# The residual of an eight-core conv and scan kernel as four row tiles, with a second output buffer and one semaphore per block

## The chip, the cores and the metric

The kernel runs on all 8 NeuronCores of one Trainium2 chip. Each core computes one image of a batch of eight; the cores exchange nothing. The metric is device time in microseconds of the slowest core. A core has five engines with instruction streams of their own (PE for matmuls, DVE, ACT, POOL, SP) and 16 DMA engines. DMAs are issued here by SP and by ACT, each with a queue of its own.

## The reference, cut to what matters

Two layers. The first is a bank of dilated convolutions and a linear attention; its output has rank 17, so the kernel keeps it in factored form: `u` (17 rows x 16384 pixels) and `gmat` (17 x 128), whose product is the layer's output, `x` below. The second layer is a selective scan over the 16384 pixels, then:

```python
    x = _mamba(x, W_in, conv_w, conv_b, W_x, W_dt, b_dt, A_log, D, W_out)
    ...
    x = jax.nn.silu(_group_norm(x, gn_gamma, gn_beta))
    return x + x_hsi
```

`x_hsi` is the output of the first layer: the residual. Everything is fp32.

## The kernel before, in words

Three phases, each a block of five instruction streams, with a barrier of all engines between two.

Phase A (`phase_a`) computes the first layer and leaves `un_dram` (the normalized `u`) and `gmat_dram` in DRAM.

Phase B (`phase_b`) is the scan. It runs over 32 chunks (NCH) of 512 pixels (CH), software-pipelined: the order of the work on each engine is written out by hand in one loop over `km` per engine. At the end of a chunk's work PE multiplies by `w_out` into a PSUM bank (`out_product`, L1031), ACT copies it into `o_sb` (`copy_out`, L838), DVE takes its statistics (`statistics`, L1156) and SP stores it to `o_dram` (`store_o`, L628). There is one `o_sb`, so the copy of chunk km waits for `o_stored` (the store of chunk km-1) and for `bn_done`. `phase_b` also prepares for phase C: `load_ahead` (L643, L648) reads seven of the eight blocks of 2048 pixels (CB) of `o_dram` back into the place of the scan's state `h`, as soon as PE and POOL have read the states for the last time, and then `u` into the place of `b_all`. SP takes these loads in the order in which they are written, and `load_ahead` stands ahead of `store_o(km - 2)` in its loop. POOL zeroes `gm`, and SP then loads `gmat` four times into it, at partitions 17 g and column group g. At its end SP waits for all these transfers, `o_stored` of all 32 stores among them.

Phase C (`phase_c`) needs the moments of the whole output. SP loads `gn` (gamma and beta, 1 KB) and the eighth block. DVE and PE reduce the moments over groups of channels, ACT takes a root, and DVE makes `scale` and `shift`, for which it waits for `gn` (L1310). Then eight blocks follow: ACT computes `Silu(scale * o + shift)` (L1259), PE the residual `gmat^T u` (L1279), DVE adds the two (L1320), and ACT issues the store of the sum (L1247). PE needs four matmuls of 512 pixels per block:

```python
                for g in range(GROUPS):
                    last = nc.tensor.matmul(res_ps[:, k % 2, CH * g:CH * g + CH], gm[:, g], u_t[0:KU * GROUPS, k],
                                            start=True, stop=True)
```

`u_t` holds four groups of 17 rows (KU), one per 512 pixels; every matmul reads all 68 rows, and `gm[:, g]` is zero outside the rows of group g. `res_ps` and `act_t` hold two blocks, `r_t` four.

Of the kernel before, what the change touches and what calls it, by code (L numbers as in the profile page):

```python
# [5 lines left out]
F32 = mybir.dt.float32  # L6
# [7 lines left out]
N = H * W  # L14

M = 16
CH = 512
# [27 lines left out]
NCB = N // CB  # L45
AHEAD_BLOCKS = 7
GROUPS = CB // CH

# [436 lines left out]

def phase_b(nc, t, w_xz, h, b_all, gm, un_dram, gmat_dram, o_dram, bc_dram, moments):

# [5 lines left out]
    with ExitStack() as ctx:  # L493
# [32 lines left out]
        y = sb("y", [128, 2, CH])  # L526
        o_sb = sb("o_sb", [128, CH])
        stats = sb("stats", [C, NCH, 6])
# [14 lines left out]
        w_zeroed = stage("w_zeroed")  # L543
        o_ahead, gm_zeroed, gm_in, u_ahead = stage("o_ahead"), stage("gm_zeroed"), stage("gm_in"), stage("u_ahead")
        un_in = [stage("un_in0"), stage("un_in1")]
# [14 lines left out]
        turned = [stage("turned0"), stage("turned1")]  # L560
        out_mm, o_copied, bn_done, o_stored = stage("out_mm"), stage("o_copied"), stage("bn_done"), stage("o_stored")
        marked = stage("marked")
# [21 lines left out]
        def _(sp):  # L584
# [39 lines left out]
            def store_o(km):  # L624
                if not 0 <= km < NCH:
                    return
                after(sp, "o_copied", km + 1)
                sp.dma_start(o_dram[:, km * CH:(km + 1) * CH], o_sb[:]).then_inc(o_stored, 16)  # L628

            def load_ahead(km):  # L630

                if km != NCH:
                    return
                per_block = S // NCB
                for k in range(AHEAD_BLOCKS):
                    for n in range(per_block * k, per_block * k + per_block):
                        if n in TURNED:
                            after(sp, "turn_mm0", NT * (NCH - 1) + TURNED.index(n) + 1)
                            after(sp, "turn_mm1", NT * (NCH - 1) + TURNED.index(n) + 1)
                        else:  # L640
                            after(sp, "hc_done", WS * (NCH - 1) + WEIGHED.index(n) + 1)
                    after(sp, "o_stored", 16 * ((k + 1) * CB // CH))
                    sp.dma_start(o_blocks(h)[:, k], o_dram[:, k * CB:(k + 1) * CB]).then_inc(o_ahead, 16)  # L643
                after(sp, "dbxp_done", len(ON_POOL) * NCH)
                for g in range(GROUPS):
                    u_of_group = un_dram[:, CH:CH + N].rearrange("k (j g n) -> k j g n", g=GROUPS, n=CH)[:, :, g]
                    for rows in (slice(0, 16), slice(16, KU)):
                        sp.dma_start(u_blocks(b_all)[KU * g + rows.start:KU * g + rows.stop], u_of_group[rows]  # L648
                                     ).then_inc(u_ahead, 16)

            after(sp, "gm_zeroed", 1)
            for g in range(GROUPS):
                sp.dma_start(gm[KU * g:KU * g + KU, g], gmat_dram).then_inc(gm_in, 16)
            after(sp, "consts", 1)
# [3 lines left out]
            for km in range(-3, NCH + 2):  # L658
                store_bc(km + 1)
                load_c(km, 1)  # L660
                load_c(km, 2)
                load_c(km + 1, 0)
                load_b(km + 1, 0)
                load_b(km + 1, 1)
                load_un(km + 3)
                load_ahead(km)
                store_o(km - 2)
                load_b(km + 1, 2)

            after(sp, "o_ahead", 16 * AHEAD_BLOCKS)  # L670
            after(sp, "u_ahead", 32 * GROUPS)
            after(sp, "gm_in", 16 * GROUPS)
            after(sp, "o_stored", 16 * NCH)
            after(sp, "bc_stored", 16 * NCH)
# [8 lines left out]
        def _(pool):  # L683
            pool.memset(gm[:], 0.0).then_inc(gm_zeroed, 1)  # L684
            pool.memset(ident[:], 0.0).then_inc(built, 1)
# [62 lines left out]
        def _(act):  # L748
# [83 lines left out]
            def copy_out(km):  # L832
                if not 0 <= km < NCH:
                    return
                after(act, "out_mm", km + 1)
                after(act, "o_stored", 16 * km)
                after(act, "bn_done", km)
                nc.scalar.activation(o_sb[:], p_ps[:, OUT_BANK], ACT.Copy).then_inc(o_copied, 1)  # L838

# [245 lines left out]
        def _(dve):  # L1085
# [66 lines left out]
            def statistics(km):  # L1152
                if not 0 <= km < NCH:
                    return
                after(dve, "o_copied", km + 1)
                nc.vector.bn_stats(stats[:, km], o_sb[:]).then_inc(bn_done, 1)  # L1156

# [43 lines left out]

def phase_c(nc, t, o_dram, h, b_all, gm, moments, out):

    with ExitStack() as ctx:
# [24 lines left out]
        rooted = sem("rooted")  # L1229
        o_in = [sem(f"o_in{k}") for k in range(NCB)]  # L1230
        silu_done = sem("silu_done")
# [5 lines left out]
        @block.sync  # L1237
        def _(sp):
            sp.dma_start(gn[:], t["gn"]).then_inc(gn_in, 16)
            for k in range(AHEAD_BLOCKS, NCB):  # L1240
                sp.dma_start(o_t[:, k], o_dram[:, k * CB:(k + 1) * CB]).then_inc(o_in[k], 16)

        @block.scalar
        def _(act):
# [7 lines left out]
            for k in range(NCB):  # L1252

                if k >= AHEAD_BLOCKS:
                    act.wait_ge(o_in[k], 16)

                if k >= 2:
                    act.wait_ge(added, k - 1)
                nc.scalar.activation(act_t[:, k % 2], o_t[:, k], ACT.Silu, bias=shift[:], scale=scale[:]  # L1259
                                     ).then_inc(silu_done, 1)  # L1260
                if k >= 1:
                    store(k - 1)
# [4 lines left out]
        @block.tensor  # L1267
        def _(pe):

            pe.wait_ge(step, STEPS_BEFORE_SHARE)  # L1270
            nc.tensor.matmul(res_ps[:, 1, 0:2], share[:], moments[:], start=True, stop=True).then_inc(share_mm, 1)  # L1271
            for k in range(NCB):

                if k == 1:
                    pe.wait_ge(step, STEPS_BEFORE_SHARE + 1)
                if k >= 2:
                    pe.wait_ge(added, k - 1)
                for g in range(GROUPS):
                    last = nc.tensor.matmul(res_ps[:, k % 2, CH * g:CH * g + CH], gm[:, g], u_t[0:KU * GROUPS, k],  # L1279
                                            start=True, stop=True)  # L1280
                last.then_inc(res_mm, 1)
# [46 lines left out]
def build(nc, t, out):  # L1328
# [5 lines left out]
    with nc.sbuf_tensor("moments", [C, 2], F32) as moments, nc.sbuf_tensor("w_xz", [KD, 2 * DI], F32) as w_xz:  # L1334
        phase_a(nc, t, uq, gmat_dram, un_dram, w_xz)
        with (nc.sbuf_tensor("h", [128, S, 2, CH], F32) as h,
              nc.sbuf_tensor("b_all", [128, BSLOTS, CG, CH], F32) as b_all,
              nc.sbuf_tensor("gm", [KU * GROUPS, GROUPS, C], F32) as gm):
            phase_b(nc, t, w_xz, h, b_all, gm, un_dram, gmat_dram, o_dram, bc_dram, moments)
            phase_c(nc, t, o_dram, h, b_all, gm, moments, out)  # L1340

# [43 lines left out]
```

## Time and profile before

| | us |
|---|---|
| time before, median of 3 runs | 1982.33 |
| lowest and highest | 1981.61, 1982.38 |
| profiled execution, own time | 1980.54 |
| its span, core 2 (the slowest) | 1978.3 |
| spans of the eight cores | 1974.4 to 1978.3 |

The profile is one execution, with times in us from the first instruction of a core. PE is the matmul, PEld the load of its weights; SPq and ACTq are DMA issues on the queues of SP and ACT. A matmul in fp32 leaves two records. "Idle before" is the time in which an engine stood still, with what ended it. The share of busy time is a mean over three phases with different limits: PE is busy 89% of the span, ACT 79%, DVE 76%, POOL 72%. Phase A ends near 330, phase B near 1914.7.

### The profile page before, as it was taken

The page shows a single profiled execution, that of the slowest core. Times are in us where ns is not written, and L with a number is a line of the kernel's source. Part 1 is how long each engine was busy: PE and PEld are TensorE (multiplying, and loading weights), DVE is VectorE, ACT ScalarE, POOL GpSimd, SP SyncE. Part 2 cuts the span into 40 slices and gives each one's busy share as a digit, 9 for nine tenths or more (in the row PEclk, how much of TensorE's full clock was granted, in tenths as well). Part 3 has the DMA queues.
Part 4 walks back from the last instruction along what each step waited for, and adds up shares of the span by engine and source line. Part 5 has one row for each costly group of instructions (what it writes and reads, how often), then busy time and mean ns, then how long its engine had stood idle before and what let it go on. Part 6 is the DMA issues. An engine that isn't in the chain of part 4 may idle for free. (4 is left out here: it accounts for less than half of the span.)

```text
span 1977.2 us, 29308 instructions; the slowest of 8 cores (1974.4 to 1978.3 us)
## 1 busy us (share of the span) xinstructions
PE 1766.0 (89%) x9255; PEld 985.4 (50%) x9255; DVE 1512.8 (77%) x1501; ACT 1559.2 (79%) x2875; POOL 1427.0 (72%) x631
## 2 busy tenths in 40 slices
PE   6999992699999999999999999999999899999878
PEld 2433431255555555555555555555555555555543
DVE  1121213599999999999999999999999999999933
ACT  1232322699999999999999999999999999999962
POOL 2000000699999999999999989899999999999910
PEclk9999996599999999999999999999999999999985
DMA  7000011433333333333333333333333333333263
GB/s 193 5 5 5 5 25 38 157 100 106 106 106 106 108 111 121 106 106 106 112 110 106 116 106 106 106 106 107 107 113 113 121 106 108 120 102 117 81 189 153
DMA packets 50843, 198.75 MB, mean 101 GB/s; under 512 B 9307, under 2 KB 14387, under 8 KB 35332
## 3 DMA queue, kind: packets, MB, share of 16 engines
q1 hardware_dynamic: 47184, 187.29, 30.2%
q10 hardware_dynamic: 3508, 9.59, 1.3%
q8 instruction: 77, 1.26, 0.3%
q14 instruction: 74, 0.61, 0.1%
HBM read 175.70 MB, written 21.15 MB: 100 GB/s over the span
## 5 line engine op out<-in xcount | busy, mean ns | idle before, releaser
L700 POOL TENSOR_TENSOR dbx_p<-dtx,b_all 128x1024 f32<-128x1024 f32 x384 | 895.4, 2362 | 30.4 <-DVE h L1140 22.8
L1140 DVE TENSOR_TENSOR_SCAN h<-d_a,h,dbx_p 128x512 f32<-128x512 f32 x744 | 901.7, 1263 | 8.7 <-ACT d_a L812 5.8
L812 ACT ACTIVATE d_a<-dt,a_neg 128x512 f32<-128x512 f32 x1024 | 704.8, 695 | 67.2 <-DVE h L1140 58.1
L828 ACT ACTIVATE hct<-p_ps,c_t 128x256 f32<-128x256 f32 x1280 | 528.7, 471 | 6.7 <-PE p_ps L1006 3.0
L714 POOL TENSOR_TENSOR hc<-h,c_all 128x1024 f32<-128x1024 f32 x192 | 452.0, 2371 | 95.0 <-DVE h L1140 91.1
L1006 PE MATMUL p_ps<-ident,h 128*128 128x128 f32 x2560 | 377.8, 279 | 67.1 <-ACT hct L828 65.2
L1006 PEld LDWEIGHTS p_ps<-ident,h 128*128 128x128 f32 x2560 | 292.5, 141 | 279.9 <-ACT hct L828 152.6
L993 PE MATMUL y_ps<-hc,ident 128*128 128x512 f32 x768 | 388.9, 631 | 0.0
L1018 PE MATMUL y_ps<-ident,hct 128*128 128x128 f32 x2560 | 324.3, 273 | 1.1 <-ACT hct L828 1.1
L1140 DVE TENSOR_TENSOR_SCAN h<-d_a,h,dbx_v 128x512 f32<-128x512 f32 x248 | 302.4, 1261 | 18.4 <-ACT d_a L812 18.4
L1018 PEld LDWEIGHTS y_ps<-ident,hct 128*128 128x128 f32 x2560 | 289.2, 141 | 38.1 <-issue 34.5
L684 POOL MEMSET gm<- 68x512 f32 x1 | 0.5, 521 | 316.5 <-POOLq L55 316.5
L298 PE MATMUL conv_ps<-image,w_taps 128*32 128x512 f32 x1440 | 222.5, 595 | 0.0
L993 PEld LDWEIGHTS y_ps<-hc,ident 128*128 128x128 f32 x768 | 137.1, 199 | 151.7 <-issue 150.5
L395 DVE RECIPROCAL k_inv<-k_nrm 128x4 f32<-128x4 f32 x32 | 5.7, 178 | 231.2 <-ACT k_nrm L247 231.2
L1118 DVE TENSOR_TENSOR dbx_v<-dtx,b_ps 128x1024 f32<-128x1024 f32 x128 | 152.9, 1194 | 24.0 <-PE b_ps L975 24.0
L975 PE MATMUL b_ps<-low_bc,spread 16*128 16x512 f32 x256 | 145.5, 648 | 10.4 <-DVE dbx_v L1118 10.4
L298 PEld LDWEIGHTS conv_ps<-image,w_taps 128*32 128x32 f32 x1440 | 63.6, 109 | 127.5 <-issue 126.8
L258 ACT ACTIVATE s_sb<-s_ps 1x512 f32<-1x512 f32 x32 | 18.8, 587 | 117.8 <-PE s_ps L312 117.8
L923 PE MATMUL p_ps<-un,w_xz 49*128 49x512 f32 x128 | 43.8, 765 | 73.0 <-ACT zs L776 43.9
L1150 DVE TENSOR_TENSOR y<-y_ps,zs 128x1024 f32<-128x1024 f32 x32 | 39.1, 1223 | 87.9 <-PE y_ps L993 87.9
L724 POOL TENSOR_TENSOR dtx<-dt,xc 128x1024 f32<-128x1024 f32 x32 | 75.7, 2365 | 21.2 <-ACT dt L803 21.2
(130 smaller groups left out, 1356.4 us busy)
## 6 DMA issues: line engine op xcount, KB each, us to landing
b_all<-bc_dram SPq DMA_DIRECT2D x96, 1024.0 KB, 6.2
c_all<-bc_dram SPq DMA_DIRECT2D x96, 512.0 KB, 4.1
image<-in_x SPq DMA_DIRECT2D x4, 2048.0 KB, 18.2
o_dram<-o_sb SPq DMA_DIRECT2D x32, 256.0 KB, 3.8
h<-o_dram SPq DMA_DIRECT2D x8, 1024.0 KB, 7.6
out<-r_t ACTq DMA_DIRECT2D x8, 1024.0 KB, 3.9
un<-un_dram SPq DMA_DIRECT2D x128, 32.0 KB
un<-un_dram SPq DMA_DIRECT2D x128, 2.0 KB
```

Source lines behind the costliest of these rows:

```text
L298: return nc.tensor.matmul(conv_ps[BR * (i + 1):BR * (i + 2), p], w_taps[:, i, n, :], image[:, y1:y1 + ROWS, x1:x1 + W], start=False, stop= ...
L700: nc.gpsimd.tensor_tensor(dbx_p[:, i % POOL_SLOTS], dtx[:, km % 2], b_all[:, at % BSLOTS, i % CG].unsqueeze(1).broadcast_to([128, 2, CH]), ...
L714: nc.gpsimd.tensor_tensor(hc[:, run % HC], h[:, n], c_all[:, at % CSLOTS, i % CW].unsqueeze(1).broadcast_to([128, 2, CH]), ALU.mult).then_ ...
L724: nc.gpsimd.tensor_tensor(dtx[:, km % 2], dt[:, km % 2], xc[:, km % XB], ALU.mult).then_inc(dtx_done, 1)
L812: nc.scalar.activation(d_a[:, run % DA], dt[:, km % 2, half], ACT.Exp, scale=a_neg[:, half, n:n + 1]).then_inc(a_done, 1)
L828: last = nc.scalar.activation(hct[:, run % TURN_SLOTS, 2 * i + j], p_ps[:, TURN_BANK[i], 256 * j:256 * j + 256], ACT.Identity, scale=c_t[: ...
L975: nc.tensor.matmul(b_ps[:, run % BPS], spread[32:48, ON_DVE.index(n)], low_bc[32:48, km % 2], start=True, stop=True).then_inc(b_mm, 1)
L993: last = nc.tensor.matmul(y_ps[:, half], ident[:], hc[:, run % HC, half], start=False, stop=(n == Y_ORDER[-1]))
L1006: last = nc.tensor.transpose(p_ps[:, TURN_BANK[i], 256 * j + 128 * half:256 * j + 128 * half + 128], h[:, n, half, c0:c0 + 128], ident[:])
L1018: last = nc.tensor.matmul(y_ps[:, half, 128 * j:128 * j + 128], hct[:, (NT * km + ti) % TURN_SLOTS, j, 128 * half:128 * half + 128], ident ...
L1118: nc.vector.tensor_tensor(dbx_v[:, i % DVE_SLOTS], dtx[:, km % 2], b_ps[:, run % BPS].unsqueeze(1).broadcast_to([128, 2, CH]), ALU.mult).t ...
L1140: nc.vector.tensor_tensor_scan(h[:, n, half], d_a[:, run % DA], dbx, zero_col[:] if km == 0 else h[:, n, half, CH - 1:CH], ALU.mult, ALU.a ...
```

## The change

The four groups of `u_t` and of `gm` now lie at partitions 0, 32, 64 and 96. Each matmul reads the 17 rows of its group alone, and so uses row groups of PE that the other three don't use; `gm` needs no zeros. `o_sb` holds two chunks, with a semaphore `o_stored` for each; the copy of chunk km waits for the store of chunk km-2. `load_ahead` issues `u` first and then the seven blocks of `o_dram`, and stands behind `store_o` in SP's loop. Each block has a semaphore `o_in[k]`, which ACT waits for in phase C; PE waits there for `u_in`; SP no longer waits for these at the end of phase B, and waits for `o_stored` only in phase C, ahead of the eighth block.

```diff
-        o_sb = sb("o_sb", [128, CH])
...
-                sp.dma_start(o_dram[:, km * CH:(km + 1) * CH], o_sb[:]).then_inc(o_stored, 16)
+                sp.dma_start(o_dram[:, km * CH:(km + 1) * CH], o_sb[:, km % 2]).then_inc(o_stored[km % 2], 16)
...
+                after(sp, "dbxp_done", len(ON_POOL) * NCH)
+                for g in range(GROUPS):
+                    u_of_group = un_dram[:, CH:CH + N].rearrange("k (j g n) -> k j g n", g=GROUPS, n=CH)[:, :, g]
+                    for rows in (slice(0, 16), slice(16, KU)):
+                        sp.dma_start(u_blocks(b_all)[32 * g + rows.start:32 * g + rows.stop], u_of_group[rows]
+                                     ).then_inc(u_in, 16)
...
-                    after(sp, "o_stored", 16 * ((k + 1) * CB // CH))
-                    sp.dma_start(o_blocks(h)[:, k], o_dram[:, k * CB:(k + 1) * CB]).then_inc(o_ahead, 16)
...
+                    for p in range(2):
+                        sp.wait_ge(o_stored[p], 8 * ((k + 1) * CB // CH))
+                    sp.dma_start(o_blocks(h)[:, k], o_dram[:, k * CB:(k + 1) * CB]).then_inc(o_in[k], 16)
...
-                sp.dma_start(gm[KU * g:KU * g + KU, g], gmat_dram).then_inc(gm_in, 16)
+                sp.dma_start(gm[32 * g:32 * g + KU], gmat_dram).then_inc(gm_in, 16)
...
+                store_o(km - 2)
                 load_ahead(km)
-                store_o(km - 2)
                 load_b(km + 1, 2)
 
-            after(sp, "o_ahead", 16 * AHEAD_BLOCKS)
-            after(sp, "u_ahead", 32 * GROUPS)
             after(sp, "gm_in", 16 * GROUPS)
-            after(sp, "o_stored", 16 * NCH)
...
-            pool.memset(gm[:], 0.0).then_inc(gm_zeroed, 1)
...
                 after(act, "out_mm", km + 1)
-                after(act, "o_stored", 16 * km)
-                after(act, "bn_done", km)
-                nc.scalar.activation(o_sb[:], p_ps[:, OUT_BANK], ACT.Copy).then_inc(o_copied, 1)
+                if km > 1:
+                    act.wait_ge(o_stored[km % 2], 16 * (km // 2))
+                after(act, "bn_done", km - 1)
+                nc.scalar.activation(o_sb[:, km % 2], p_ps[:, OUT_BANK], ACT.Copy).then_inc(o_copied, 1)
...
             sp.dma_start(gn[:], t["gn"]).then_inc(gn_in, 16)
+            for p in range(2):
+                sp.wait_ge(o_stored[p], 8 * NCH)
             for k in range(AHEAD_BLOCKS, NCB):
...
-                if k >= AHEAD_BLOCKS:
-                    act.wait_ge(o_in[k], 16)
+                act.wait_ge(o_in[k], 16)
...
+            pe.wait_ge(u_in, 32 * GROUPS)
...
-                    last = nc.tensor.matmul(res_ps[:, k % 2, CH * g:CH * g + CH], gm[:, g], u_t[0:KU * GROUPS, k],
+                    last = nc.tensor.matmul(res_ps[:, k % 2, CH * g:CH * g + CH], gm[32 * g:32 * g + KU],
+                                            u_t[32 * g:32 * g + KU, k],
                                             start=True, stop=True)
```

SP's queue moves at one place, from its last broadcast loads of phase B to phase C. Before:

```order
L613 DMA c_all<-bc_dram 128x1024 [waits B_hc_done] x2
L628 DMA o_dram<-o_sb 128x512 [waits B_o_copied]
L643 DMA h<-o_dram 128x2048 [waits B_turn_mm1,B_turn_mm0,B_o_stored]
...
L643 DMA h<-o_dram 128x2048 [waits B_turn_mm1,B_o_stored,B_turn_mm0,B_hc_done]
L648 DMA b_all<-un_dram 16x8x512 [waits B_dbxp_done]
...
L628 DMA o_dram<-o_sb 128x512 [waits B_o_copied] x2
L493 UNCONDITIONAL_BRANCH [waits B_b_in0,B_un_in1,B_b_in1,B_un_in0,B_b_in2,B_bc_stored,B_c_in0,B_o_stored,B_c_in1,B_gm_in,B_c_in2,B_u_ahead,B_o_ahead]
L1237 UNCONDITIONAL_BRANCH [waits barrier_Pool_Activation_PE_DVE_SP_release]
L1239 DMA gn<-in_gn 128x2
L1241 DMA h<-o_dram 128x2048
```

And after the change (`h<-o_dram` are the blocks of the output, `b_all<-un_dram` the groups of `u`):

```order
L613 DMA c_all<-bc_dram 128x1024 [waits B_hc_done] x2
L628 DMA o_dram<-o_sb 128x512 [waits B_o_copied] x2
L639 DMA b_all<-un_dram 16x8x512 [waits B_dbxp_done]
...
L650 DMA h<-o_dram 128x2048 [waits B_turn_mm1,o_stored0,B_turn_mm0,o_stored1]
...
L650 DMA h<-o_dram 128x2048 [waits o_stored0,B_turn_mm1,o_stored1,B_turn_mm0,B_hc_done]
L628 DMA o_dram<-o_sb 128x512 [waits B_o_copied]
L494 UNCONDITIONAL_BRANCH [waits B_b_in1,B_b_in2,B_b_in0,B_c_in0,B_un_in1,B_c_in1,B_un_in0,B_c_in2,B_bc_stored,B_gm_in]
L1233 UNCONDITIONAL_BRANCH [waits barrier_Pool_Activation_PE_DVE_SP_release]
L1235 DMA gn<-in_gn 128x2
L1239 DMA h<-o_dram 128x2048 [waits o_stored1,o_stored0]
```

The store of the last chunk but one has moved ahead of the seven loads of `h` and the eight of `b_all`, the eight have moved ahead of the seven, and the branch that ends the phase waits for none of them.

## Rows read from the trace of the kernel before

**Rows 1.** Head of the page.
```profile
span 1978.3 us, 29308 instructions; the slowest of 8 cores (1974.4 to 1978.3 us)
```

**Rows 2.** The chain that ended last, in order of time: start us, us, what.
```profile
1916.75 54.84 PE res_ps L1279 x64
```

**Rows 3.** Busy time of each engine in a stretch of phase C.
```profile
core 2: us, PE busy (x) PEld busy (x) DVE busy (x) ACT busy (x) POOL busy (x), PEclk, DMA share, GB/s
1943.00:1950.00 7.00, 7.00 (x9) 2.70 (x8) 2.29 (x1) 2.09 (x1) 0.00 (x0) 0.50 0.38 157
```

**Rows 4.** Timeline of all engines from the last output product.
```profile
1906.00 1.96 PE L1031 MATMUL p_ps<-y,w_out 128*128 128x512 f32 x4 [1.41 <-DVE y L1150]
1911.51 0.60 ACT L838 ACTIVATE o_sb<-p_ps 128x512 f32<-128x512 f32 x1 [7.93 <-issue]
...
1914.74 0.34 SPq L1239 DMA_DIRECT2D gn<-in_gn  x1
...
1918.03 0.16 DVE L1310 RECIPROCAL m<-g_std 128x1 f32<-128x1 f32 x1 [0.62 <-DMA gn<-in_gn]
...
1919.05 4.08 ACT L1259 ACTIVATE act_t<-h,shift,scale 128x2048 f32<-128x2048 f32 x2
1923.92 2.29 DVE L1320 TENSOR_TENSOR r_t<-act_t,res_ps 128x2048 f32<-128x2048 f32 x1 [5.04 <-PE res_ps L1279]
1926.24 0.38 ACTq L1247 DMA_DIRECT2D out<-r_t  x1
1926.67 2.09 ACT L1259 ACTIVATE act_t<-h,shift,scale 128x2048 f32<-128x2048 f32 x1 [3.54 <-DVE r_t L1320]
```

**Rows 5.** Timeline of SP, end of phase B, from short stretches.
```profile
1852.21 0.43 SPq L628 DMA_DIRECT2D o_dram<-o_sb  x1
...
1872.41 0.32 SPq L643 DMA_DIRECT2D h<-o_dram  x1
...
1893.50 0.32 SPq L643 DMA_DIRECT2D h<-o_dram  x1
...
1900.33 0.49 SPq L628 DMA_DIRECT2D o_dram<-o_sb  x1
```

**Rows 6.** Issue to landing: the 32 stores of o_sb, then the 8 of the result.
```profile
DMA to landing us min/median/max: 2.0/4.0/11.1
...
DMA to landing us min/median/max: 3.8/3.9/3.9
```

**Rows 7.** Timeline of PE: phase A, then two rows of phase B.
```profile
101.66 0.61 PE L298 MATMUL conv_ps<-image,w_taps 128*32 128x512 f32 x3
...
1043.41 1.13 PE L966 MATMUL p_ps<-low_bc,w_dt 32*128 32x512 f32 x4
...
1049.33 1.12 PE L975 MATMUL b_ps<-low_bc,spread 16*128 16x512 f32 x2
```

**Rows 8.** Groups by line, PEld: busy us, mean ns, idle before.
```profile
L1279 PEld LDWEIGHTS res_ps<-b_all,gm 68*128 68x128 f32 x64 | 21.4, 337 | 32.0 <-issue 32.0
```

**Rows 9.** DMA in stretches (columns as in rows 3; the last two are the DMA's).
```profile
1874.80:1880.60 5.80, 4.92 (x30) 3.23 (x28) 5.80 (x6) 5.39 (x12) 5.80 (x3) 1.00 0.94 362
1885.20:1911.00 25.80, 20.74 (x110) 13.36 (x108) 7.13 (x7) 15.72 (x29) 2.44 (x2) 0.99 0.95 257
1889.00:1900.00 11.00, 10.39 (x70) 7.90 (x69) 2.10 (x3) 8.68 (x18) 2.34 (x1) 1.00 1.02 325
1917.00:1920.20 3.20, 3.20 (x5) 1.13 (x5) 1.09 (x7) 2.73 (x3) 0.00 (x0) 0.50 0.93 325
1927.00:1930.00 3.00, 3.00 (x5) 1.34 (x4) 0.00 (x0) 1.76 (x1) 0.00 (x0) 0.50 0.85 350
```

**Rows 10.** Timeline of ACT: the copy of the last chunk but one.
```profile
1887.80 0.59 ACT L838 ACTIVATE o_sb<-p_ps 128x512 f32<-128x512 f32 x1
```

**Rows 11.** Timeline, start of phase B.
```profile
330.76 0.52 POOL L684 MEMSET gm<- 68x512 f32 x1 [317.74 <-POOLq L55]
...
338.56 0.18 DVE L1098 TENSOR_SCALAR dbx_v<-dbx_v 128x32 f32<-128x32 f32 x1 [5.85 <-issue]
```

More of the change, by code:

```diff
@@ L46 @@
 AHEAD_BLOCKS = 7
+AHEAD_AT = NCH
 GROUPS = CB // CH
@@ L483, in slot_user_before, with phase_b @@
     return (i - slots, 0) if i >= slots else (max(k for k in range(len(states)) if k % slots == i % slots), 1)
-def phase_b(nc, t, w_xz, h, b_all, gm, un_dram, gmat_dram, o_dram, bc_dram, moments):
+def phase_b(nc, t, w_xz, h, b_all, gm, o_sb, o_stored, o_in, u_in, un_dram, gmat_dram, o_dram, bc_dram, moments):
     with ExitStack() as ctx:
@@ L543, in phase_b @@
         w_zeroed = stage("w_zeroed")
-        o_ahead, gm_zeroed, gm_in, u_ahead = stage("o_ahead"), stage("gm_zeroed"), stage("gm_in"), stage("u_ahead")
+        gm_in = stage("gm_in")
         un_in = [stage("un_in0"), stage("un_in1")]
@@ L560, in phase_b @@
         turned = [stage("turned0"), stage("turned1")]
-        out_mm, o_copied, bn_done, o_stored = stage("out_mm"), stage("o_copied"), stage("bn_done"), stage("o_stored")
+        out_mm, o_copied, bn_done = stage("out_mm"), stage("o_copied"), stage("bn_done")
         marked = stage("marked")
@@ L627, in store_o @@
                 after(sp, "o_copied", km + 1)
-                sp.dma_start(o_dram[:, km * CH:(km + 1) * CH], o_sb[:]).then_inc(o_stored, 16)
+                sp.dma_start(o_dram[:, km * CH:(km + 1) * CH], o_sb[:, km % 2]).then_inc(o_stored[km % 2], 16)
             def load_ahead(km):
-                if km != NCH:
+                if km != AHEAD_AT:
                     return
                 per_block = S // NCB
+                after(sp, "dbxp_done", len(ON_POOL) * NCH)
[4 more added lines that the diff above has]
+                                     ).then_inc(u_in, 16)
                 for k in range(AHEAD_BLOCKS):
@@ L641, in load_ahead @@
                             after(sp, "hc_done", WS * (NCH - 1) + WEIGHED.index(n) + 1)
-                    after(sp, "o_stored", 16 * ((k + 1) * CB // CH))
-                    sp.dma_start(o_blocks(h)[:, k], o_dram[:, k * CB:(k + 1) * CB]).then_inc(o_ahead, 16)
[L644 to L651, printed above, removed]
+                    for p in range(2):
+                        sp.wait_ge(o_stored[p], 8 * ((k + 1) * CB // CH))
+                    sp.dma_start(o_blocks(h)[:, k], o_dram[:, k * CB:(k + 1) * CB]).then_inc(o_in[k], 16)
             for g in range(GROUPS):
-                sp.dma_start(gm[KU * g:KU * g + KU, g], gmat_dram).then_inc(gm_in, 16)
+                sp.dma_start(gm[32 * g:32 * g + KU], gmat_dram).then_inc(gm_in, 16)
             after(sp, "consts", 1)
@@ L1155, in statistics @@
                 after(dve, "o_copied", km + 1)
-                nc.vector.bn_stats(stats[:, km], o_sb[:]).then_inc(bn_done, 1)
+                nc.vector.bn_stats(stats[:, km], o_sb[:, km % 2]).then_inc(bn_done, 1)
             for km in range(-1, NCH + 2):
@@ L1199, in _, with phase_c @@
             nc.vector.bn_aggr(moments[:], stats[:].rearrange("c k s -> c (k s)")).then_inc(marked, 1)
-def phase_c(nc, t, o_dram, h, b_all, gm, moments, out):
+def phase_c(nc, t, o_dram, h, b_all, gm, o_stored, o_in, u_in, moments, out):
     with ExitStack() as ctx:
@@ L1229, in phase_c @@
         rooted = sem("rooted")
-        o_in = [sem(f"o_in{k}") for k in range(NCB)]
         silu_done = sem("silu_done")
@@ L1337, in build @@
               nc.sbuf_tensor("b_all", [128, BSLOTS, CG, CH], F32) as b_all,
-              nc.sbuf_tensor("gm", [KU * GROUPS, GROUPS, C], F32) as gm):
-            phase_b(nc, t, w_xz, h, b_all, gm, un_dram, gmat_dram, o_dram, bc_dram, moments)
-            phase_c(nc, t, o_dram, h, b_all, gm, moments, out)
+              nc.sbuf_tensor("gm", [128, C], F32) as gm,
+              nc.sbuf_tensor("o_sb", [128, 2, CH], F32) as o_sb,
+              nc.semaphore("u_in") as u_in, ExitStack() as ctx):
+            o_stored = [ctx.enter_context(nc.semaphore(f"o_stored{p}")) for p in range(2)]
+            o_in = [ctx.enter_context(nc.semaphore(f"o_in{k}")) for k in range(NCB)]
+            phase_b(nc, t, w_xz, h, b_all, gm, o_sb, o_stored, o_in, u_in, un_dram, gmat_dram, o_dram, bc_dram, moments)
+            phase_c(nc, t, o_dram, h, b_all, gm, o_stored, o_in, u_in, moments, out)
 def kernel(x, **w):
```

## The prediction

> **What bounds the kernel now.** I read the head of the profile's page, then the chain of waits that ended last, then the last 70 us engine by engine. The change touches the end of phase B and all of phase C; they take the last 4% of a span of 1978.3 us [rows 1].
>
> In the chain the reader is to see its one long entry: 54.84 us of the residual's matmuls, 64 records, from the start of phase C to its last addition [rows 2]. One record follows another after 54.84 / 64 = 0.857 us, and two records make one fp32 matmul, so a block of four matmuls takes 8 x 0.857 = 6.86 us. The granted clock of that stretch is 0.50, the 1.2 GHz level, with PE busy throughout, ACT 2.09 us of 7 and DVE 2.29 of 7 [rows 3]. The addition waits for PE each time (5.04 us before the first) [rows 4], the store waits for the addition. So phase C is bound by PE, and eight blocks of it are worth 55 us.
>
> The end of phase B has a second, smaller stall. The last output matmul ends at 1907.96, but ACT's copy into o_sb starts at 1911.51, after 7.93 us idle [rows 4]. ACT waits there for the store of the chunk before: issued at 1900.33 [rows 5], and the slowest store landed 11.1 us after its issue [rows 6], at 1911.4. It stood in SP's queue behind the o and u loads issued just ahead of it. That row also says how SP's queue works: what is issued later lands after what was issued before.
>
> **The change part by part.**
>
> *Row tiles.* Before, each of the four matmuls read all 68 rows (the other groups' weights were zeros); now each has 17 rows in a row group of its own. Nothing in phase C shows such tiles, but phase B does. There two matmuls of 32 rows, at partitions 0 and 64, take 1.13 us for four records; one matmul alone takes 1.12 us for two; and two of 128 rows, one after the other, 1.96 us for four [rows 4, 7]. Two row tiles thus run for the price of one. In phase A three column tiles run together, three records of 512 columns in 0.61 us [rows 7]. Four row tiles lie between one matmul's 2 x 0.857 = 1.71 us a block (all side by side) and 6.86 us (none). I take 1.71 us plus 0.34 us for the first weight load [rows 8], 2.05 us, as nothing in the rows speaks against four. The granted clock I leave at 0.50; at 1.00 PE's block would halve, which the next paragraph's work hides either way.
>
> *What is late next in phase C.* ACT does one Silu and one store issue per block. From one store issue to the end of the next Silu it takes 1926.67 + 2.09 - 1926.24 = 2.52 us [rows 4]. DVE's addition takes 2.29 us [rows 4]. PE starts block k+2 when addition k is done and runs beside addition k+1: 2.05 us under 2.29. A 1,048,576 B store keeps the 16 DMA engines fully busy for about 0.85 x 3.0 = 2.55 us [rows 9]. So ACT and the DMA engines are level. I take 2.65 us a block, 0.1 us over the larger, since two chains at the same pace wait for each other now and then. The bounds are 2.52 us (ACT alone) and, if sustained stores go no faster than the sustained loads of 325 GB/s [rows 9], 1.0486 MB / 325 GB/s = 3.23 us. The nearest row is the store's own, so I stay near it.
>
> The Trainium skill (HBM Reference, Specifications) says that the two cores of a memory domain share its bandwidth, about 358 GB/s each when both stream. By that a store would take 2.93 us and eight of them 2.2 us more than my sum.
>
> *o_sb held twice.* The copy of chunk 31 now waits for the store of chunk 29, issued 1852.21 [rows 5] and long landed, so it starts at about 1908.05: 3.46 us earlier. The statistics and the barrier follow it, so phase C starts at 1914.74 - 3.46 = 1911.3. SP's last wait on o_stored goes too; the barrier waits for DVE's statistics of the same copy as well, so I count nothing more for it.
>
> *The loads moved on SP's queue.* This is the cost of the change. Before, seven o loads were issued from 1872.41 to 1893.50, then eight u loads, then the store of chunk 30 [rows 5]. Now that store comes first, and it waits for ACT's copy of 1887.80, which ends at 1888.39 [rows 10]; SP is held there, and behind it stand the u loads and then all o loads. At 1874.80 to 1880.60 two o loads would have moved; that time is lost. The queue now holds, in order:
> - u loads, issued from 1888.9. First data about 2.4 us after issue (1872.41 against the first busy stretch from 1874.8) [rows 5, 9]: 1891.3. Their length: 1885.20 to 1911.00 is 25.8 us at a share of 0.95, 24.5 us of full DMA; five o loads at 0.94 x 5.8 / 2 = 2.73 us and a chunk's store, a quarter of 2.55 us, lie in it [rows 9]; 10.2 us are left. End 1901.5. (At the loads' 325 GB/s their 1.1 MB would take 3.4 us; that is the low end.)
> - seven o loads between 2.73 us and 0.93 x 3.2 = 2.98 us [rows 9]; I take 2.85: 20.0 us. End 1921.5.
> - the store of chunk 31, 0.7 us: 1922.2.
> - gn, issued by SP at the start of phase C: 0.5 us for its landing: 1922.7.
>
> gn is 1 KB, but the scale and shift of every Silu need it. Before, it was issued at 1914.74 into an empty queue, and DVE waited 0.62 us for it, to 1918.03; the first Silu started 1.02 us later [rows 4]. Now the first Silu starts at 1923.7, 4.65 us later than before, although phase C itself starts 3.46 us earlier. PE, with its first two blocks done by 1917, waits as well. The last o load (block 7) now also waits for both o_stored: before, it moved by 1920.20, 5.5 us after phase C began [rows 4, 9], so now by about 1929, and block 7's Silu comes at 1923.7 + 17. Covered.
>
> *At no cost.* The memset of gm is gone from POOL (0.52 us at 330.76), and SP's first loads of phase B, which waited for it, start earlier; but DVE stands still until 338.56 [rows 11] for weights on ACT's queue, which no edit touches. At most 0.5 us to gain, none to lose; I take 0. The o_in and u_in waits name loads that land before gn, by queue order. Inside the loop the copy's waits are now for a store of two chunks ago, which landed long before.
>
> *The sum.* First Silu at 1923.7. Silu 2.09 + addition 2.29 + gaps: first store issued at +4.5; in the profiled execution data follow 0.8 us after issue (1926.24; the burst from 1927) [rows 4, 9], so +5.3. Eight stores of 2.65 = 21.2: +26.5. From the last byte to landing 3.9 - 0.8 - 2.55 = 0.5 us [rows 6], and 0.4 to the end of the span (PE's chain to 1971.6, addition 2.29, store 3.9, span 1978.3) [rows 1, 2, 4, 6]: 1.0. End at 1923.7 + 27.5 = 1951.2, 27.1 us less than 1978.3. The profiled execution took 1980.54 us, so 1953.4; the median of the three runs, 1982.33, is 1.8 us above it. Forecast 1955.2 us. About 0.2% (4 us) is what a measurement of this kernel can tell from no change.
>
> **The rivals.**
>
> *gn is not held up.* If a later small load passes the o loads, phase C's setup runs as before, 4.31 us from its start (1914.74 to 1919.05), so the first Silu is at 1915.6 and the end near 1944.1 with 1 us for o loads beside the stores: 1948.1 us. Against it: the store that took 11.1 us [rows 6]. For it: that was another kind of transfer. 12%.
>
> *Stores at the loads' rate.* Eight times 0.58 us more: 1959.8 us. For it: all eight cores store without pause now, before at a share of 0.38 [rows 3]. Against: every store of the profiled execution landed after 3.8 to 3.9 us [rows 6], with no sign of a neighbour. 14%.
>
> *Only two tiles side by side.* 3.43 us a block. PE's block 2 starts after addition 0 at 1928.1 and ends at 1931.9, block 7 five times 3.43 us later at 1949.0; addition, store and end 6.6 us: 1955.7, so 1959.7 us. 7%.
>
> *No tiles side by side.* PE's six blocks after 1928.1 take 6.86 each: 1969.3, end 1975.9, so 1979.9 us, no change that can be told. The edit would then not do what it says. Against it stand the tiles of phase B [rows 7]. 4%.
>
> *Slower: tiles in series with their weight loads bare.* Before, each 0.337 us weight load ran under the matmul ahead of it [rows 8]. If a row tile lets neither another matmul nor a load run beside it, a block takes 8 x (0.857 + 0.337) = 9.55 us; eight from 1913.1 (1911.3 and the 1.8 us that PE's first block came after the phase's start) end at 1989.5, and the kernel at 1996.1, so 2000.1 us. It decides from 7.3 us a block up, where late gn and slow PE together pass the old end. Against it: four records in 1.13 us leave no room for bare loads [rows 7]. 3%.
>
> **How the numbers follow.** The forecast's own case has 60%: 1953 to 1960 us with the bounds on o loads and pace, 1948 with the u loads' low end. The range 1947 to 1963 takes in early gn, slow stores and two tiles; beyond it lie 7% of rivals and the tails of my case. Only the serial case falls within 0.2% (4%), only the bare loads over it (3%): faster 0.93, same 0.04, slower 0.03.
>
> **What would show it.** In the changed kernel's profile: the four matmuls of a block starting together, PE near 2 us a block; ACT's copy of chunk 31 directly after the last output matmul; DVE's reciprocal waiting for gn until about 1922.7 and the first Silu 1 us behind; additions 2.5 to 2.8 us apart; a DMA share near 1 from 1891 to 1922 and again from 1929. The forecast is wrong if gn lands by 1916, if additions are over 3 us apart, or if they wait for PE.

## The result, and the profile after

The changed kernel takes 1956.95 us (median), beside 1982.36 us for the kernel before in the same comparison: a ratio of 0.9867, 95% interval [0.9848, 0.9886], so 25.4 us less. The forecast of 1955.2 us was 1.8 us low, and the measured time lies inside its range. In some executions the cores of a die show a lower granted clock and the time is longer: 1956.95 is a median with one of these in it (1956.76 without), and the times further down are medians without them, up to 1.9 us under those that the expectations quote.

The head of the page of the changed kernel, and its chain of waits. Rows 1 and 2 are the ones to lay beside it.

```profile
span 1955.0 us, 29317 instructions; the slowest of 8 cores (1949.9 to 1955.0 us)
...
DMA 1%; ACT 1%; DVE 1%; ACTq 0%; issue 0%; DVEq 0%
DMA gn<-in_gn 1%; ACT act_t L1256 1%; DVE r_t L1319 0%; ACTq L1245 0%; DVE shift L1312 0%; DVE scale L1310 0%; DVE m L1309 0%; DVE m L1311 0%; ACTq L1255 0%; DVEq L1307 0%; DVEq L1316 0%
```

The residual's matmuls, 54.84 us of the chain in [rows 2], are gone from it. At its head stands a transfer of 1 KB, gn. The chain stops at the last addition; what the stores do after it is in the DMA rows below.

The timeline of the changed kernel from the end of phase B on, all engines (start us, us, engine, line, operation, and in brackets the idle time before and what ended it).

```profile
1888.91 0.32 SPq L628 DMA_DIRECT2D o_dram<-o_sb  x1
...
1889.27 5.26 SPq L639 DMA_DIRECT2D b_all<-un_dram  x8
...
1895.08 3.44 SPq L650 DMA_DIRECT2D h<-o_dram  x7
...
1906.50 1.95 PE L1028 MATMUL p_ps<-y,w_out 128*128 128x512 f32 x4 [1.41 <-DVE y L1147]
...
1908.49 0.60 ACT L835 ACTIVATE o_sb<-p_ps 128x512 f32<-128x512 f32 x1 [4.41 <-PE p_ps L1028]
...
1911.16 0.34 SPq L1235 DMA_DIRECT2D gn<-in_gn  x1
...
1912.89 2.99 PE L1277 MATMUL res_ps<-b_all,gm 17*128 17x512 f32 x16
...
1924.01 0.16 DVE L1309 RECIPROCAL m<-g_std 128x1 f32<-128x1 f32 x1 [10.39 <-DMA gn<-in_gn]
...
1924.90 4.08 ACT L1256 ACTIVATE act_t<-h,shift,scale 128x2048 f32<-128x2048 f32 x2 [9.65 <-DVE shift L1312]
1927.08 4.49 DVE L1319 TENSOR_TENSOR r_t<-act_t,res_ps 128x2048 f32<-128x2048 f32 x2 [2.22 <-ACT act_t L1256]
1929.40 0.38 ACTq L1245 DMA_DIRECT2D out<-r_t  x1
...
1934.35 4.29 PE L1277 MATMUL res_ps<-b_all,gm 17*128 17x512 f32 x16 [0.64 <-DVE r_t L1319]
...
1941.78 4.49 DVE L1319 TENSOR_TENSOR r_t<-act_t,res_ps 128x2048 f32<-128x2048 f32 x2 [0.40 <-ACT act_t L1256]
```

Four things to see. PE does two blocks in 4.29 us, 2.15 us each, and it now waits for DVE (0.64 us); in [rows 4] DVE waited for it. ACT's copy at 1908.49 follows the output product (1906.50 + 1.95) at once, where 3.5 us lay between them in [rows 4]. The reciprocal then stands 10.39 us for gn. And the last two additions end at 1941.78 + 4.49 = 1946.27, 8.7 us before the end of the span.

How long gn and the eight result stores of the changed kernel took from issue to landing (least, median, most); [rows 6] had 3.8, 3.9 and 3.9 us for the stores.

```profile
DMA to landing us min/median/max: 12.7/12.7/12.7
...
DMA to landing us min/median/max: 4.1/6.3/8.2
```

The stores queue up behind each other. Stretches of the changed kernel, the first from the end of phase B and the others from phase C (busy us of each engine, and at the end the granted clock, the DMA share and GB/s), show on what:

```profile
1872.00:1889.00 17.00, 14.43 (x88) 10.60 (x87) 16.05 (x15) 14.92 (x31) 13.62 (x6) 0.98 0.01 1
...
1916.00:1921.00 5.00, 0.00 (x0) 0.00 (x0) 0.00 (x0) 0.00 (x0) 0.00 (x0) 0.50 1.00 315
1921.00:1926.00 5.00, 0.00 (x0) 0.00 (x0) 0.75 (x4) 1.10 (x1) 0.00 (x0) 0.50 0.22 79
...
1934.00:1938.00 4.00, 3.54 (x16) 1.03 (x16) 3.60 (x3) 3.30 (x3) 0.00 (x0) 0.50 1.05 365
1938.00:1942.00 4.00, 3.29 (x16) 1.04 (x16) 3.60 (x3) 3.30 (x3) 0.00 (x0) 0.50 1.01 354
1942.00:1946.00 4.00, 1.53 (x8) 0.00 (x0) 4.00 (x2) 1.95 (x1) 0.00 (x0) 0.50 1.02 344
1946.00:1950.00 4.00, 0.00 (x0) 0.00 (x0) 0.27 (x1) 0.00 (x0) 0.00 (x0) 0.50 1.02 350
1950.00:1954.00 4.00, 0.00 (x0) 0.00 (x0) 0.00 (x0) 0.00 (x0) 0.00 (x0) 0.50 0.83 295
```

From 1872 to 1889 the DMA engines all but stand still: SP waits with the store of chunk 30, and all loads stand behind it (before, the first o load went out at 1872.41 [rows 5]). From 1916 to 1921 no engine works, and the DMA engines are full with o loads: everybody waits for gn behind them. From 1934 on they are full again, with stores, at 344 to 365 GB/s. At 350 a block of 1.0486 MB takes 3.0 us, while the additions come 2.45 us apart (1941.78 - 1927.08 over six). So the stores set the end: the first one's data start 0.8 us after its issue, at 1930.2, and with the share of the last stretch they end near 1953.4; 23.2 us for eight is 2.9 us each.

### The profile page after: what moved, and what is told of

Read it like the earlier page. It is cut to its first block and busy times, and to the rows that moved or that the text cites. A ratio compares the mean times of both kernels' runs of the same rounds, so it can differ in the third digit from the quotient of the medians.

```text
span 1955.0 us, 29317 instructions; the slowest of 8 cores (1949.9 to 1955.0 us)
## 1 busy us (share of the span) xinstructions
PE 1729.7 (88%) x9255; PEld 968.5 (50%) x9255; DVE 1512.6 (77%) x1501; ACT 1559.1 (80%) x2875; POOL 1426.8 (73%) x630
```

## The experiments

All times are medians; "ratio" is to the kernel before, timed on the same chip in the same comparison (1981.6 to 1982.9 us there).

| kernel | us | ratio, 95% interval |
| --- | --- | --- |
| change, less the tiles | 1977.66 | 0.9978 [0.9967, 0.9988] |
| before, and the tiles alone | 1953.78 | 0.9853 [0.9839, 0.9867] |
| the same again | 1952.01 | 0.9849 [0.9834, 0.9863] |
| change, again, beside the row above | 1955.61 | 0.9869 [0.9854, 0.9883] |
| change, gn on ACT's queue | 1954.93 | 0.9860 [0.9846, 0.9874] |
| change, loads first on SP | 1946.00 | 0.9844 [0.9794, 0.9894] |
| change, loads first, gn on ACT's queue | 1946.47 | 0.9815 [0.9801, 0.9829] |
| change, loads first, one o_sb | 1951.88 | 0.9843 [0.9829, 0.9857] |
| change, all loads waited for at phase B's end | 1959.52 | 0.9881 [0.9865, 0.9897] |
| change, half of each result block stored | 1950.47 | 0.9835 [0.9821, 0.9849] |

**The tiles alone.** The kernel before with this edit, without the memset of `gm`, and nothing else:

```diff
-                sp.dma_start(gm[KU * g:KU * g + KU, g], gmat_dram).then_inc(gm_in, 16)
+                sp.dma_start(gm[32 * g:32 * g + KU], gmat_dram).then_inc(gm_in, 16)
...
-                        sp.dma_start(u_blocks(b_all)[KU * g + rows.start:KU * g + rows.stop], u_of_group[rows]
+                        sp.dma_start(u_blocks(b_all)[32 * g + rows.start:32 * g + rows.stop], u_of_group[rows]
...
-                    last = nc.tensor.matmul(res_ps[:, k % 2, CH * g:CH * g + CH], gm[:, g], u_t[0:KU * GROUPS, k],
+                    last = nc.tensor.matmul(res_ps[:, k % 2, CH * g:CH * g + CH], gm[32 * g:32 * g + KU],
+                                            u_t[32 * g:32 * g + KU, k],
```

> The kernel before with the row tiles alone: one o_sb, the old waits, the o loads ahead of the u loads and of the store on SP's queue. My theory (the gain is the row tiles'; the rest of the change gives 3.5 us at the copy and takes back about 5 by holding gn behind the loads): phase C starts near 1914.7 as before, gn lands by 1918, first Silu near 1919, first store's data near 1924.2, eight stores at 2.93 us as in the changed kernel's profile, end of the span 1948 to 1949, time near 1951 us, that is 5 to 6 us under the changed kernel's 1957. Rival (second o_sb and separate waits are part of the gain): 1957 us or more.

It took 1953.78 us, about midway between the two. Its cores run apart more than those of the change: ACT's copy of chunk 31 still waits for the store before it, and the first Silu starts between 1909.5 us on core 4 and 1924.2 on core 7; in the change all eight start it between 1919.8 and 1924.9. That makes this run the one that shows what the stores share. Stretches of two neighbouring cores, 0 and 1, of this kernel (columns as above):

```profile
core 0: us, PE busy (x) PEld busy (x) DVE busy (x) ACT busy (x) POOL busy (x), PEclk, DMA share, GB/s
...
1924.00:1928.00 4.00, 3.31 (x16) 0.89 (x16) 3.65 (x3) 3.35 (x3) 0.00 (x0) 0.50 1.01 422
1927.50:1930.50 3.00, 2.35 (x15) 0.76 (x16) 2.65 (x3) 2.48 (x2) 0.00 (x0) 0.50 0.99 410
...
1936.00:1940.00 4.00, 0.00 (x0) 0.00 (x0) 1.29 (x1) 0.00 (x0) 0.00 (x0) 0.50 1.01 352
...
1944.00:1946.00 2.00, 0.00 (x0) 0.00 (x0) 0.00 (x0) 0.00 (x0) 0.00 (x0) 0.50 0.00 0
...
core 1: us, PE busy (x) PEld busy (x) DVE busy (x) ACT busy (x) POOL busy (x), PEclk, DMA share, GB/s
...
1924.00:1928.00 4.00, 1.74 (x8) 0.52 (x8) 4.00 (x2) 3.15 (x2) 0.00 (x0) 0.50 0.24 98
1927.50:1930.50 3.00, 2.90 (x13) 0.51 (x8) 2.61 (x2) 2.90 (x2) 0.00 (x0) 0.50 0.98 404
...
1936.00:1940.00 4.00, 3.89 (x16) 1.00 (x16) 3.65 (x2) 3.50 (x2) 0.00 (x0) 0.50 1.03 350
...
1944.00:1946.00 2.00, 0.00 (x0) 0.00 (x0) 0.00 (x0) 0.00 (x0) 0.00 (x0) 0.50 1.01 426
```

While core 1 moves little, core 0 stores at 422 GB/s. From 1936 to 1940, with both storing, each has about 350. When core 0 is done, core 1 goes up to 426. The fall to 350 doesn't come at once: core 1's stores begin at 1927, and from 1927.5 to 1930.5 the two still move 410 and 404 GB/s; the runs don't show what sets this delay of some 4 us. (Each core's times run from its own first instruction; that rates fall and rise on both cores within about 1 us says that the two clocks agree.) The share reads 1.0 at 350 GB/s as at 426. Cores 2 and 3 do the same in the same stretches (426 beside 125; 358 beside 346; 434 beside 8), and core 4 stores at 416 from 1920 to 1924, while its neighbour 5 is at 35. A store of 1.0486 MB thus takes 2.5 us alone and, in a longer stream, 3.0 us beside the neighbour's. The Trainium skill (HBM Reference, Specifications) has both figures: about 358 GB/s for each core of a memory domain when both stream, and about 425 for one alone. Both agree with these rows, but for the first 4 us of two streams.

**The change without the tiles.** The three hunks above, undone in the changed kernel (with the memset of gm).

> The changed kernel without the row tiles (gm zeroed, 68 rows per matmul); o_sb twice, order and waits as changed. My theory: the first Silu stays near 1925, PE then takes six blocks of 6.83 us from the first addition at 1929.4: last block 1970.4, end of the span near 1977, time near 1979 us, within 0.2% of before. Rival (queue and buffers carry a good part of the 25 us): 1970 us or less.

It took 1977.66 us, by the theory. Rows of PE, ACT's first Silu and one addition of this kernel:

```profile
1912.27 13.30 PE L1279 MATMUL res_ps<-b_all,gm 68*128 68x512 f32 x16
...
1922.06 4.08 ACT L1258 ACTIVATE act_t<-h,shift,scale 128x2048 f32<-128x2048 f32 x2 [7.37 <-DVE shift L1313]
...
1933.89 2.29 DVE L1320 TENSOR_TENSOR r_t<-act_t,res_ps 128x2048 f32<-128x2048 f32 x1 [5.16 <-PE res_ps L1279]
```

Two blocks cost 13.30 us again, and the additions, 6.82 us apart, wait for PE as in [rows 4]. Here the other edits do gain 4 to 5 us: PE's first block starts at 1912.27 instead of 1916.75 [rows 2], since matmuls don't need gn, and the late gn hides behind PE.

**The change and the tiles alone, side by side.** The two kernels timed again on one chip, as the first two comparisons were made apart.

> The changed kernel itself, timed beside the kernel with the row tiles alone on one chip. So far, in separate comparisons, it took 1956.95 us and the tiles alone 1953.78. Theory (the second o_sb and the readers' own waits bring phase C's work no sooner, since the u loads ahead of the o loads and gn behind them take back all of it): 1955.5 to 1957.5 us here, 1.5 to 4 us over the tiles alone. Rival (the rest of the change is worth its 3.46 us of the copy): below the tiles alone by 2 us or more.

> The kernel before with the four row tiles alone, timed again beside the whole change. Theory: 1953 to 1955 us, 1.5 to 4 us under the whole change. Rival: 1957 us or more, over the whole change.

1955.61 us (1954.99 to 1956.28) for the change and 1952.01 (1951.21 to 1953.97 over all runs) for the tiles alone: single runs don't overlap, though the intervals of the two ratios do at their ends. The order is the theory's. With tiles, the other edits together cost 3.6 us. The next runs tell which of them.

**gn on ACT's queue.** In the changed kernel:

```diff
-            sp.dma_start(gn[:], t["gn"]).then_inc(gn_in, 16)
...
+            act.dma_start(gn[:], t["gn"]).then_inc(gn_in, 16)
             act.wait_ge(step, STEPS_BEFORE_ROOT)
```

> The changed kernel with gn issued by ACT at the start of phase C instead of by SP. My theory (gn is late because it stands behind 7 MB on SP's own queue): gn lands 3 to 5 us after 1911.2, first Silu near 1916.5, stores from 1921.5 share the DMA engines with the rest of the loads and the eighth block; the DMA engines then have 26.4 us of work from 1922 on: end of the span near 1949.5, time near 1951.5 us. Rival (gn is late because all 16 DMA engines are full, whichever queue it is on): gn at 1922 or later, time 1957 us as changed.

Neither side was met: 1954.93 us. On a queue of its own gn still took 7.6 us to land; in the row of this kernel the reciprocal waits half as long as before the edit.

```profile
1920.63 0.16 DVE L1309 RECIPROCAL m<-g_std 128x1 f32<-128x1 f32 x1 [5.26 <-DMA gn<-in_gn]
...
1939.20 2.29 DVE L1319 TENSOR_TENSOR r_t<-act_t,res_ps 128x2048 f32<-128x2048 f32 x1 [0.79 <-DMA out<-r_t]
```

So both hold it up: the place in SP's queue, and the o loads that keep the DMA engines full, whichever queue gn is on. The first Silu came 3.4 us sooner (1921.52), but the end only 0.7 to 1.8 us (against 1955.61 or 1956.76), no more than two comparisons of one kernel differ by: the second row shows an addition that waits for a store to free its buffer. The stores had become the bound by then.

**The loads first.** In the changed kernel, SP's order of before: o loads, then u loads, then the store of chunk 30.

```diff
-                store_o(km - 2)
                 load_ahead(km)
+                store_o(km - 2)
```

and within `load_ahead` the loop over the u groups moves behind the o loads.

> The changed kernel with the order of before on SP's queue: seven o loads, then u, then the store of the last chunk but one; tiles, two o_sb and separate waits stay. My theory: o loads start at 1872 again, all loads have landed by 1911, gn lands near 1914.5, first Silu near 1916, stores from 1921, eight at 2.93 us: end of the span 1945.5 to 1947, time near 1948 us, 9 us under the changed kernel. Rival (the order on the queue costs nothing, the late first Silu has another cause): 1957 us.

1946.0 us, 2 us under the theory's time; of the five runs behind it four lie between 1945.4 and 1947.9, and one of 1973.0 widens the interval of the ratio. The rows of the o loads, the copy, gn, the reciprocal and the first Silus of this kernel:

```profile
1871.99 21.34 SPq L644 DMA_DIRECT2D h<-o_dram  x7
...
1907.52 0.60 ACT L835 ACTIVATE o_sb<-p_ps 128x512 f32<-128x512 f32 x1 [4.42 <-PE p_ps L1028]
...
1910.19 0.35 SPq L1235 DMA_DIRECT2D gn<-in_gn  x1
...
1913.28 0.16 DVE L1309 RECIPROCAL m<-g_std 128x1 f32<-128x1 f32 x1 [0.63 <-DMA gn<-in_gn]
...
1914.29 4.08 ACT L1256 ACTIVATE act_t<-h,shift,scale 128x2048 f32<-128x2048 f32 x2
```

The o loads go out 23 us sooner than in the change (1871.99 for 1895.08), the copy is as early, and gn lands after 3.0 us. The Silu comes 10.6 us sooner than in the change, the end 10.9 us sooner (span 1944.1). So the order on SP's queue costs the change 9.6 to 10.8 us (against 1955.61 or 1956.76), more than its second o_sb gains. The edit undoes two moves at once, the store ahead of the loads and u ahead of o; what each costs by itself is not shown.

**The loads first, and gn on ACT's queue.** Both edits above.

> The changed kernel with o loads, u loads and then the store of chunk 30 on SP's queue, and gn issued by ACT at the start of phase C. With the loads first, gn landed 3.0 us after its issue and the time was 1947.9 us. Theory (both the place behind the loads in SP's queue and the full DMA engines hold gn up; with the loads first both are nearly gone): gn lands about 2 us after its issue, the first Silu comes up to 1 us earlier, the time is 1946.9 to 1948 us. Rival (the queue alone holds gn up): gn lands at once on either queue and the time is the same 1947.9. Rival (what gn still waits for is worth more, since the late first Silu of the slowest core sets the end): 1945 us or less.

1946.47 us, no more apart from the kernel before it (1946.0) than two comparisons of one kernel are. gn took 2.9 us, and the reciprocal no longer waits for it (0.42 us, for ACT's root): with the loads out of its way, its queue does not matter.

**The loads first, one o_sb.** The copy waits for the store of the chunk before:

```diff
                 if km > 1:
                     act.wait_ge(o_stored[km % 2], 16 * (km // 2))
-                after(act, "bn_done", km - 1)
+                if km > 0:
+                    act.wait_ge(o_stored[(km - 1) % 2], 16 * ((km - 1) // 2 + 1))
+                after(act, "bn_done", km)
```

> The changed kernel with the loads first on SP's queue (1947.9 us), but the copy of each chunk waits for the store of the chunk before, as with one o_sb. Theory (the second o_sb takes away the stall of 3.46 us in front of phase C, and with the loads first nothing else takes its place): the copy of chunk 31 starts about 1911 instead of 1907.5, the first Silu about 3.5 us later, 1951 to 1951.8 us. Rival (something else, such as the u loads or gn, holds phase C up as long anyway): 1948 to 1949 us.

1951.88 us, as the theory had it, 5.4 over the kernel with both buffers and gn on ACT's queue in the same comparison, and 5.9 over the loads first alone in another. The copy's row in this kernel:

```profile
1913.43 0.60 ACT L837 ACTIVATE o_sb<-p_ps 128x512 f32<-128x512 f32 x1 [9.37 <-DMA o_dram<-o_sb]
```

9.37 us idle instead of 4.42: the stall is 4.95 us here, and all of it reaches the end. The second o_sb is worth 5 to 6 us, once gn is not late.

**The waits back at the end of phase B.** In the changed kernel:

```diff
+            for k in range(AHEAD_BLOCKS):
+                sp.wait_ge(o_in[k], 16)
+            sp.wait_ge(u_in, 32 * GROUPS)
+            for p in range(2):
+                sp.wait_ge(o_stored[p], 8 * NCH)
             after(sp, "gm_in", 16 * GROUPS)
```

> The changed kernel, but SP waits at the end of phase B for all loads of the o and u blocks and for the chunk stores, so that the barrier stands behind them, as in the kernel before. Theory (the late gn already held phase C up about as long as this wait does, so leaving the waits to the readers bought little): the loads land at about 1922.7, the barrier follows, gn then has an empty queue, the reciprocal comes 3.3 us after phase C's start at about 1926, the first Silu at about 1927 instead of 1924.9, and the time is 1958.5 to 1960 us, against 1957.0. Rival (the DMA engines' total work sets the end whatever the first Silu does): 1957 us, no difference. Rival (the readers' own waits carry the gain of phase C's start): 1963 us or more.

1959.52 us, as the theory had it. Phase C began at 1924.91, gn came within 2.8 us, and the first Silu started at 1929.21, 4.3 us later than in the change (1927 was expected). The readers' own waits are worth 2.8 us against the first figure of the change (1956.76) and 3.9 against the second (1955.61), where the intervals of the ratios overlap; the late gn had eaten the rest of the 13.7 us (1924.91 - 1911.16) by which they let phase C begin sooner.

**Half of each result block stored.** In the changed kernel; the second half of every block of the output is left out.

```diff
-                act.dma_start(out[0, :, k * CB:k * CB + CB], r_t[:, k % CBUF]).then_inc(stored[k % CBUF], 16)
+                act.dma_start(out[0, :, k * CB:k * CB + CB // 2], r_t[:, k % CBUF, 0:CB // 2]).then_inc(stored[k % CBUF], 16)
```

> The changed kernel, but of each result block only the first half of the columns is stored; the other half of the output is left out. Theory (the eight stores, 2.93 us each without a pause, end 7 us after the last addition and set the end): with half the bytes a store takes about 1.5 us, each ends before the next addition, and the end comes about 3 us behind the last addition at 1946.3, so a span near 1949.5 instead of 1955.0 and 1951 to 1952 us. Rival (ACT's Silus and DVE's additions set the pace, the stores only follow): last addition and end unchanged but for a shorter last store, 1.3 us less, 1955.5 us. Rival (the stores also slow the additions by their buffers or by the memory they share): additions move under 2.4 us apart and the time is 1950 us or less.

1950.47 us, 0.5 us under the theory. The last additions of this kernel, and then one of its stretches:

```profile
1939.89 4.49 DVE L1319 TENSOR_TENSOR r_t<-act_t,res_ps 128x2048 f32<-128x2048 f32 x2 [0.40 <-ACT act_t L1256]
```

```profile
1938.00:1942.00 4.00, 3.53 (x16) 0.52 (x8) 3.60 (x2) 3.90 (x2) 0.00 (x0) 0.50 0.65 262
```

The additions keep their pace (2.44 us), the DMA engines have room, and the span ends at 1947.5, 3.1 us behind the last addition (1944.38) instead of 8.7. So in the change the store stream, not Silus and additions, sets the end: 5 to 6 us hang on it (against 1955.61 or 1956.76).

**Two tries at that stream,** on the kernel with the loads first and gn on ACT's queue: SP issues the stores in place of ACT; then also the first block in two halves.

```diff
-                if k >= 1:
-                    store(k - 1)
...
+            for k in range(NCB):
+                sp.wait_ge(added, k + 1)
+                sp.dma_start(out[0, :, k * CB:k * CB + CB], r_t[:, k % CBUF]).then_inc(stored[k % CBUF], 16)
```

```diff
+PIECES = [(0, 0, CB // 2), (0, CB // 2, CB // 2)] + [(k, 0, CB) for k in range(1, NCB)]
```

> The kernel with the loads first and gn on ACT's queue (1947.1 us), with the result stores issued by SP instead of ACT. ACT's Silus no longer wait behind a store that waits for the addition. Theory (the store stream of 2.93 us a block sets the end, and ACT's place in issuing only sets the additions' pace of 2.44 us under it): additions move to 2.3 us apart, the stores stay 2.93 us each, the time is 1946.5 to 1947.5 us. Rival (ACT's issues delay the stream): 1944 us or less.

> The kernel before this one (loads first, gn on ACT's queue, stores issued by SP), with the first result block worked in two halves (Silu, addition and store each of 1024 columns), the others as before. Theory (the end is the start of the store stream plus eight times 2.93 us): the first store starts half a Silu and half an addition sooner, 1.05 + 1.15 = 2.2 us, the stream has no gap after it, the end comes 2 us earlier, 1944.5 to 1945.5 us. Rival (the pace of Silus and additions, or the slowest core's start, sets the end): no gain, 1946.5 us or more.

1947.98 us (ratio 0.9834 [0.9814, 0.9853], to 1980.5 us for the kernel before) and 1947.69 us (0.9836 [0.9819, 0.9853]): no gain from either that can be told. The first was as the theory had it, within 0.5 us: the additions came 2.3 us apart, the stores, from 1926 on, at the same 342 to 363 GB/s. In the second my expectation was wrong. The first store was issued at 1917.68, but the first whole block's addition ended at 1921.77, so the DMA engines stood at a third of their share from 1920.8 to 1923.0, and the stream began its seven whole blocks only then, little sooner than with one whole first block. Here a stream that started earlier did not end earlier, as the next block was not there in time.

## Why the prediction came out as it did

The likeliest case happened, with two terms mis-sized, and luck with the median hid half of it. In the span the forecast was 1951.2 us, and the profiled execution had 1955.0: 3.8 us more. The prediction then took 1.8 us for the median's distance from the profiled execution, which this time was 0.2 us (1956.95 less 1956.76), and 2.2 us from span to time, which was 1.8; so 2.0 us of the miss are not seen in the forecast of 1955.2.

- **What bounded the kernel before:** right. Without the tiles PE sets the pace again, with them alone the time falls by 29 to 30 us.
- **Row tiles, 2.05 us a block:** measured 2.15 us at a granted clock of 0.50. All four run side by side: two would have taken 3.43 us. The first two blocks took 2.99 us together, starting while the clock was still granted in full.
- **o_sb twice, phase C at 1911.3:** measured 1911.16. With one o_sb the stall is back.
- **The loads on SP's queue:** the mechanism was right: gn lands behind the loads. The loads kept the DMA engines full until about 1922.2, as the sum had it, but gn landed at 1911.16 + 12.7 = 1923.9 instead of 1922.7: the 0.5 us for its landing behind them was 1.7, and that is 1.2 us of the miss. The first Silu, forecast at 1923.7, started at 1924.90.
- **Pace of phase C, 2.65 us a block: the step that failed.** I took ACT and the DMA engines as level and let one pace stand for both. There were two: additions 2.45 us apart, stores 2.9 us each, which adds 23.2 - 21.2 = 2.0 us to the sum. The burst that I read at 0.85 x 3.0 us [rows 9] moved 350 / 0.85 = 412 GB/s while it ran, the rate that the kernel with the tiles alone shows for a core that stores by itself, or beside its neighbour for the first 4 us; in the kernel before, a core stored for 2.6 us in every 6.9, too short to meet the fall. The other 0.6 us of the miss lie in the tail. The Trainium skill (HBM Reference, Specifications) has about 358 GB/s for each of two streaming cores; by that a store takes 2.93 us, and the trace agrees with its 2.9.
- **At no cost:** nothing in the runs speaks against it. The last o load was issued only at 1923.79, but landed 5.8 us later, long before its Silu.

Of the rivals, gn not held up is refuted by the reciprocal's wait. Stores at the loads' rate had the right mechanism, all cores storing without pause, and too high a price, 3.23 us; the argument against it, that stores of the kernel before landed after 3.8 to 3.9 us with no sign of a neighbour, was no evidence, since their pauses left both neighbours room. The price of 2.9 us lies between the forecast's 2.65 and this rival's. Two tiles, no tiles and tiles in series would have given PE 3.43 us a block or more; it took 2.15.

## What to carry to other kernels

When a bound is removed from all cores at once, price the next one with all cores running: take a transfer's rate from a stretch in which the neighbour has moved data too for several microseconds, since a full DMA share does not tell 350 GB/s from 420. A small load that everything waits for should not stand behind large ones: large loads held back until 1 KB had to queue behind them cost about 10 us here, more than a second buffer gained. (To issue gn long before phase C would be the next thing to try; no run here does.) And test each part of a change alone: the row tiles gave 29 to 30 us, more than the whole change; the second o_sb was worth 5 to 6 us with the old order of the loads, and with the new order the rest of the change lost 3.6 us.

## What I had not expected

gn's 1 KB took 7.6 us even on a queue in which nothing stood ahead of it, while the DMA engines were full, and 2.8 to 3.1 us when the loads were done. And neighbours can be seen in each other's rates: 422 to 434 GB/s alone, 346 to 358 side by side, but only after some 4 us of both. The loads of the changed kernel do the same with a longer delay: cores 4 and 5 both move 416 to 418 GB/s from 1901.5 to 1909, and core 4 then 314 until 1922. What I could not separate is how much of the 7.6 us was spent in the shared DMA engines and how much in the memory behind them.
